# Row maxima turned by a full matmul and copied straight into the stacked queries

**Trace summary.** One profiled execution on the slowest core, in us unless ns is written; L12 is line 12 of the kernel. 1 busy time (PEld: TensorE's weight loads), 2 busy tenths in 40 slices (PEclk: granted clock), 3 DMA queues, 4 the chain that ended last, 5 costly groups with the idle time before them and its releaser, 6 DMA issues.

```text
span 177.8 us, 2954 instructions; the slowest of 8 cores (174.7 to 177.8 us)
## 1 busy us (share of the span) xinstructions
PE 150.0 (84%) x1112; PEld 95.7 (54%) x1112; DVE 90.3 (51%) x296; ACT 72.9 (41%) x136; POOL 37.7 (21%) x57
## 2 busy tenths in 40 slices
PE   0597983999999799779997797999887899999990
PEld 0235441867864355444243254355455589999980
DVE  0081458445558997665878934033695344121124
ACT  2049591743000455235557525451136148323320
POOL 8000074011463000349103606300200200000002
PEclk9999998599999999999999555599999999999998
DMA  5998000009999400000000000000000000000001
GB/s 117 242 311 291 3 0 4 0 11 322 303 321 390 180 0 4 0 0 0 2 1 7 0 1 4 1 0 4 0 0 0 0 0 6 0 0 0 4 0 30
DMA packets 2728, 11.36 MB, mean 64 GB/s; under 512 B 457, under 2 KB 1049, under 8 KB 2202
## 3 DMA queue, kind: packets, MB, share of 16 engines
q1 hardware_dynamic: 2570, 10.91, 18.7%
q10 hardware_dynamic: 144, 0.26, 0.8%
HBM read 11.02 MB, written 0.13 MB: 63 GB/s over the span
## 4 chain that ended last, share of the span: by engine, by line
PE 61%; DVE 20%; issue 5%; ACT 5%; POOL 4%; DMA 3%; POOLq 0%; DVEq 0%; ACTq 0%
PE bank L1399 9%; PE bank L1381 9%; PE bank L1264 4%; PE bank L970 4%; PE bank L965 3%; DMA w_in<-in_w_in 3%; DVE level_mem L848 3%; PE bank L1217 2%; POOL rstd L385 2%; PE bank L1037 2%; DVE x L660 2%; PE bank L1244 2%; POOL decay_mem L392 2%; DVE stats L649 2%; PE bank L1199 2%
## 5 line engine op out<-in xcount | busy, mean ns | idle before, releaser
L965 PE MATMUL bank<-warm 128*128 128x512 bf16 x91 | 24.0, 400 | 1.2 <-DVE bsuf L744 1.2
L385 POOL TENSOR_TENSOR rstd<-var,minus_half 128x2 f32<-128x2 f32 (+1 forms) x12 | 7.5, 624 | 77.4 <-DVE var L654 77.2
L442 ACT ACTIVATE level_mem<-bank 128x512 f32<-128x512 f32 (+2 forms) x30 | 12.6, 436 | 24.6 <-PE bank L1381 16.9
L848 DVE CUSTOM_DVE_ANT_0 level_mem<-bank,s_pack_sel 128x512 bf16<-128x512 f32 (+1 forms) x32 | 16.9, 554 | 7.7 <-PE bank L1217 7.7
L1399 PEld LDWEIGHTS bank<-experts,level_mem 128*128 128x128 f32 x144 | 18.6, 191 | 1.1 <-ACT level_mem L442 0.2
L1399 PE MATMUL bank<-experts,level_mem 128*128 128x128 f32 x144 | 18.9, 276 | 0.0
L1381 PE MATMUL bank<-x5T,experts 128*128 128x256 f32 x72 | 18.5, 382 | 0.0
L948 DVE SCALAR_TENSOR_TENSOR hq_mem<-bank,gates,hq_mem 128x128 f32<-128x128 f32 x16 | 5.6, 350 | 18.7 <-PE bank L1399 18.7
L442 ACT ACTIVATE decay_mem<-bank 128x896 f32<-128x896 f32 (+1 forms) x12 | 9.7, 821 | 10.6 <-PE bank L1244 9.7
L965 PEld LDWEIGHTS bank<-warm 128*128 128x128 bf16 x91 | 8.7, 102 | 9.9 <-DVE bsuf L744 1.3
L1381 PEld LDWEIGHTS bank<-x5T,experts 128*128 128x128 f32 x72 | 12.4, 191 | 1.5 <-ACT x5T L442 0.5
(11 more groups left out here) (254 smaller groups left out, 280.1 us busy)
## 6 DMA issues: line engine op xcount, KB each, us to landing
experts<-in_w SPq DMA_DIRECT2D x3, 1536.0 KB, 18.7
s_pack_sel<-in_pack_sel SPq DMA_DIRECT2D x1, 1712.0 KB, 10.1
s_pack_ffn<-in_pack_ffn SPq DMA_DIRECT2D x1, 768.0 KB, 10.9
s_pack_cross<-in_pack_cross SPq DMA_DIRECT2D x1, 748.0 KB, 12.8
s_pack_lev<-in_pack_lev SPq DMA_DIRECT2D x1, 576.0 KB, 8.6
s_pack_mem<-in_pack_mem SPq DMA_DIRECT2D x1, 576.0 KB, 13.4
s_pack_out<-in_pack_out SPq DMA_DIRECT2D x1, 384.0 KB, 11.5
s_pack_bc<-in_pack_bc SPq DMA_DIRECT2D x1, 320.0 KB, 7.2
```

The lines of the kernel that those rows point to most:

```text
L385: pool.tensor_tensor(rstd[:, k - 1, tt], var[:, k - 1, tt], minus_half[:, tt], ALU.pow).then_inc(rstd_ready[k - 1], 1)
L442: return nc.scalar.activation(out_, in_, func, **kw)
L848: last = V.tensor_tensor_reduce(out=masked_scores[:, n % 4, lo:lo + keys], in0=dst[:, lo:lo + keys], in1=tri_q[:, T - keys:], scale=1.0, s ...
L965: mmul(bank[free][:], warm[:, 0:P], warm[:], start=True, stop=True)
```

**Old kernel.**

| what | value |
|---|---|
| median of 3 runs | 180.76 us (178.94 to 181.9) |
| profiled execution, time | 179.56 us |
| its span on the slowest core | 177.8 us (cores 174.7 to 177.8) |
| PE busy | 150.0 us, 84% |
| DVE busy | 90.3 us, 51% |
| ACT busy | 72.9 us, 41% |
| chain that ended last | PE 61%, DVE 20%, issue 5%, ACT 5% |
| mean granted clock of PE, by core | 0.908 to 0.928 |

**Computes.**

```python
scores = jnp.einsum('bhqd,bhkd->bhqk', q, k) * hd ** (-0.5)
causal = jnp.tril(jnp.ones((t, t), dtype=bool))
scores = jnp.where(causal, scores, -jnp.inf)
weight = jax.nn.softmax(scores, axis=-1)
out = jnp.einsum('bhqk,bhkd->bhqd', weight, v)
```

**Change tried.** The parts of the maxima are written into a tile whose column is the row of the stack where they belong (rows 32 to 34 of each head's 51; the rows behind them move up by three). A matmul with the identity as the moving operand turns them for a whole pair and query tile, to 128 partitions, four matmuls a quad where there were two narrow turns. From there two copies, one for each head of the pairs, take the three rows into `stack_q`; both are ACT's, but in the last quad DVE makes the second. The DMA and `mT` are gone. Pairs are scored one quad behind their maxima, `weigh(0)` stands at the end of quad 2, three `keep_warm` matmuls stand in quad 2 and three in quad 3, and the first `keep_warm` of the end has four in place of six.

```diff
@@ -33,6 +33,7 @@
 NPAIR = H // 2
 QUADS = H // 4
 PARTS = 6
+MAX_ROW = 32
 LATER = 7 * OWN
 POOL_PAIRS = 6
 
@@ -191,8 +192,11 @@
         masked_scores = level_mem(0, [4, T], BF16)
         smax = sb("smax", [P, QUADS, NU, 2, 2])
         srest = sb("srest", [P, QUADS, NU, 2, 2])
-        sparts = sb("sparts", [P, QUADS, NU, 2, 3, 2], BF16)
-        mT = sb("mT", [12, QUADS, Q], BF16)
+        sparts = sb("sparts", [P, 2, NU, 2, P], BF16)
+
+        def max_part(g, i):
+            return sparts[:, g % 2].rearrange("p u r (s c) -> p u s r c", c=64)[:, :, :, :, MAX_ROW + i]
+
         prob = decay_mem(0, [4, 2, LATER])
         prob0 = hid_mem(0, [4, 2, Q])
         pvs = mix_mem(0, [2, Q])
@@ -328,8 +332,14 @@
                 engine.wait_ge(loaded[n], 16)
 
 
-        def at(par, extra=0):
-            return slice(64 * par, 64 * par + PARTS * HD + extra)
+        def at(par):
+            return slice(64 * par, 64 * par + PARTS * HD + 3)
+
+        def max_rows(par, g):
+            return stack_q[64 * par + MAX_ROW:64 * par + MAX_ROW + 3, 2 * g:2 * g + 2]
+
+        def turned_max(par):
+            return tiles(bank[1][64 * par + MAX_ROW:64 * par + MAX_ROW + 3], Q)
 
         def diagonals(n):
             slot = n % 4
@@ -353,12 +363,6 @@
             for e in range(0, SLICES, 3):
                 sp.dma_start(experts[:, e:e + 3], a["w12"][:, e:e + 3]).then_inc(experts_loaded, 16)
 
-            for g in range(QUADS):
-                sp.wait_ge(mT_sb, g + 1)
-                for par in range(2):
-                    base = 64 * par + PARTS * HD
-                    sp.dma_start(stack_q[base:base + 3, 2 * g:2 * g + 2, :],
-                                 mT[6 * par:6 * par + 6, g, :]).then_inc(appended, 16)
             for u in range(NU):
                 sp.wait_ge(x_ready[5], u + 1)
                 sp.dma_start(out[:, u], x6[:, u]).then_inc(stored, 16)
@@ -379,6 +383,7 @@
                 for hg in range(2):
                     pool.memset(vpad[:, :, 8 * hg + 4 * s:8 * hg + 4 * s + 4, 16 + s:17 + s], 1.0).then_inc(pool_set, 1)
             pool.memset(far[:], 0.0).then_inc(pool_set, 1)
+            pool.memset(sparts[:], 0.0).then_inc(pool_set, 1)
 
             def rstd_of(k, half, tt):
                 pool.wait_ge(var_ready[k - 1], half + 1)
@@ -565,9 +570,11 @@
                 act.wait_ge(q_ps, g + 1)
                 do(stack_q[:, 2 * g:2 * g + 2], tiles(bank[1], Q), ACT.Copy).then_inc(q_stacked, 1)
 
-            def maxima(g):
+            def maxima(g, *sides):
                 act.wait_ge(mT_ps, g + 1)
-                do(mT[:, g], bank[1][0:12].bitcast(BF16)[:, 0:Q], ACT.Copy).then_inc(mT_sb, 1)
+                for par in sides:
+                    last = do(max_rows(par, g), turned_max(par), ACT.Copy)
+                last.then_inc(appended, 1)
 
             def exponents(n):
                 if n >= 4:
@@ -584,19 +591,18 @@
                 if KEYS_BETWEEN[g]:
                     stacked_k(KEYS_BETWEEN[g][0])
                 if g >= 2:
-                    exponents(2 * (g - 2))
+                    exponents(2 * (g - 2) + 1)
                 if g >= 1:
-                    maxima(g - 1)
+                    maxima(g - 1, 0, 1)
                 if g + 1 < QUADS:
                     stacked_q(g + 1)
                 if KEYS_BETWEEN[g]:
                     stacked_k(KEYS_BETWEEN[g][1])
-                if g >= 2:
-                    exponents(2 * (g - 2) + 1)
+                if g >= 1:
+                    exponents(2 * (g - 1))
                 if KEYS_BETWEEN[g]:
                     stacked_k(KEYS_BETWEEN[g][2])
-            exponents(4)
-            maxima(3)
+            maxima(3, 0)
             exponents(5)
             act.wait_ge(pv_done, 2)
             do(pvs[:, 0], bank[7][:, 0:Q], ACT.Copy).then_inc(pvs_ready, 1)
@@ -851,26 +857,31 @@
                     last.then_inc(s_max, 1)
 
 
+            dve.wait_ge(pool_set, 11)
             row_maxima(0, 0, 6)
             for g in range(QUADS):
                 following = g + 1 < QUADS
                 dve.wait_ge(s_max, 6 * g + 6)
-                chain(V.tensor_copy(sparts[:, g, :, :, 0], smax[:, g]))
-                V.tensor_tensor(srest[:, g], smax[:, g], sparts[:, g, :, :, 0], ALU.subtract).then_inc(link, 1)
+                if g >= 2:
+                    dve.wait_ge(mT_ps, g - 1)
+                chain(V.tensor_copy(max_part(g, 0), smax[:, g]))
+                V.tensor_tensor(srest[:, g], smax[:, g], max_part(g, 0), ALU.subtract).then_inc(link, 1)
                 steps[0] += 1
                 if following:
                     row_maxima(g + 1, 0, 1)
                 dve.wait_ge(link, steps[0])
-                V.tensor_copy(sparts[:, g, :, :, 1], srest[:, g]).then_inc(link, 1)
+                V.tensor_copy(max_part(g, 1), srest[:, g]).then_inc(link, 1)
                 steps[0] += 1
                 if following:
                     row_maxima(g + 1, 1, 2)
                 dve.wait_ge(link, steps[0])
-                V.tensor_tensor(sparts[:, g, :, :, 2], srest[:, g], sparts[:, g, :, :, 1],
+                V.tensor_tensor(max_part(g, 2), srest[:, g], max_part(g, 1),
                                 ALU.subtract).then_inc(mp_ready, 1)
                 if following:
                     row_maxima(g + 1, 2, 6)
 
+            dve.wait_ge(mT_ps, QUADS)
+            V.tensor_copy(max_rows(1, 3), turned_max(1)).then_inc(mT_sb, 1)
             live = live_as(live_k)
             for n in range(POOL_PAIRS, NPAIR):
                 for i, diagonal in enumerate(diagonals(n)):
@@ -1193,7 +1204,7 @@
                 if g >= 1:
                     pe.wait_ge(q_stacked, g)
                 if g >= 2:
-                    pe.wait_ge(mT_sb, g - 1)
+                    pe.wait_ge(appended, g - 1)
                 for pr in range(2):
                     for i in range(3):
                         last = mmul(bank[1][:, pr * Q:(pr + 1) * Q], sel_q[:, 2 * g + pr, i], part[1][i][:],
@@ -1221,14 +1232,17 @@
             def maxima(g):
                 pe.wait_ge(q_stacked, g + 1)
                 pe.wait_ge(mp_ready, g + 1)
-                for u in range(NU):
-                    last = turn(bank[1][0:12].bitcast(BF16)[:, u * P:(u + 1) * P],
-                                sparts[:, g, u].rearrange("p r s a -> p (r s a)"), identb[:])
+                for pr in range(2):
+                    for u in range(NU):
+                        last = mmul(bank[1][:, pr * Q + u * P:pr * Q + (u + 1) * P], sparts[:, g % 2, u, pr], identb[:],
+                                    start=True, stop=True)
                 last.then_inc(mT_ps, 1)
 
 
             def turned_scores(n):
-                pe.wait_ge(appended, 32 * (n // 2) + 32)
+                pe.wait_ge(appended, n // 2 + 1)
+                if n // 2 == QUADS - 1:
+                    pe.wait_ge(mT_sb, 1)
                 if n >= 1:
                     pe.wait_ge(exp_done, 2 * n - 1)
                 for par, t in ((1, 1), (0, 1), (1, 2), (0, 0), (1, 3), (0, 2), (0, 3), (1, 0)):
@@ -1241,7 +1255,7 @@
                         dst = bank[6][:, par * Q:(par + 1) * Q]
                     else:
                         dst = bank[4 + par][:, (t - 1) * 3 * OWN:(t - 1) * 3 * OWN + w]
-                    last = mmul(dst, stack_k[at(par, 3), n, t * P:(t + 1) * P], stack_q[at(par, 3), n, t * OWN:Q],
+                    last = mmul(dst, stack_k[at(par), n, t * P:(t + 1) * P], stack_q[at(par), n, t * OWN:Q],
                                 start=True, stop=True)
                     if (par, t) == (0, 0):
                         last.then_inc(first_t0, 1)
@@ -1277,39 +1291,42 @@
                 scores(g, 0, 2)
                 if KEYS_BETWEEN[g]:
                     stack_keys(KEYS_BETWEEN[g][0])
-                if g == 2:
-                    pe.wait_ge(v_sb, 1)
                 if g >= 2:
-                    turned_scores(2 * (g - 2))
+                    turned_scores(2 * (g - 2) + 1)
                 scores(g, 2, 3)
+                if g >= 2:
+                    pe.wait_ge(k_stacked, NPAIR)
+                    keep_warm(3, 0)
                 if g >= 1:
                     maxima(g - 1)
                 scores(g, 3, 4)
                 if following:
                     stack_queries(g + 1)
-                else:
-                    weigh(0)
                 scores(g, 4, 5)
                 if KEYS_BETWEEN[g]:
                     stack_keys(KEYS_BETWEEN[g][1])
-                if g >= 2:
-                    turned_scores(2 * (g - 2) + 1)
+                if g == 1:
+                    pe.wait_ge(v_sb, 1)
+                if g >= 1:
+                    turned_scores(2 * (g - 1))
                 scores(g, 5, 6)
                 if KEYS_BETWEEN[g]:
                     stack_keys(KEYS_BETWEEN[g][2])
-            turned_scores(4)
+                if g == 2:
+                    weigh(0)
+            turned_scores(5)
+            weigh(1)
             pe.wait_ge(s_max, 6 * QUADS)
```

(17 more changed lines are left out.)

**Effect.** The kernel now needs 3.2% more time.

| | before | after |
|---|---|---|
| median | 180.25 us (178.94 to 181.9, 4 runs) | 185.31 us (184.83 to 186.75, 4 runs) |
| ratio after / before | | 1.032, 95% interval 1.022 to 1.041 |
| profiled execution | 179.56 us | 185.31 us |
| spans of its cores | 174.7 to 177.8 us | 178.4 to 183.5 us |
| mean granted clock, by core | 0.908 to 0.928 | 0.875 to 0.949 |

The kernel became slower by 3.2%. These are lines of the page of after (core 4): the span, DVE's line, the granted clock by slices, and two groups.

The account below looks back on a forecast made before the run. In quads 1 to 3 a loop of PE scores, DVE maxima and split, PE turn and ACT copy was taken as the bound. Savings of 6.1 us against 2.8 of costs gave -3.3, so 177.4 us, range 173.5 to 181.5.

Parts of the forecast that it names:

- The step that failed: Quads 2 and 3: denser PE holds the clock, so two turns of 5.83 us, 11.7 instead of 14.0, saving 2.3 us.
- The fillers in quads 2 and 3: Filler matmuls on PE in quads 2 and 3: help hold the clock, costing perhaps 0.3 us beyond PE's slack.
- The copies: Quads 1 and 2, ahead of the next queries: two copies replace one of 0.37 us, costing 2 x 0.83 = 1.7 us.
- Pair 0 in quad 1: Scoring pair 0 in quad 1 adds about 0.8 us, close to pair 6's 0.70.
- The end: Behind the last part: 6.1 us until pair 6 is scored become 2.3 at full clock, saving 3.8 us.
- The DMA: Before pair 6's scores: the DMA is not waited for, landed at 111.05 us, with pair 6 scored only at 114.80.
- The rival: Clock falls all the same; fillers, copies, extra scores at 0.50 outweigh gains: about 183 us; slower by over 2%: chance 0.08.

**Why the prediction was wrong.**

**Outcome.** Faster by 3.3 us was forecast, 177.4 us; it became slower, 185.31 us against 180.25, a ratio of 1.032 (1.022 to 1.041). A turn below is the time from the operation that writes the third part of one quad's maxima to the same operation of the next quad.

**The step that failed.** The prediction said that the fillers and earlier scores make PE denser where the clock fell, so that the clock holds and quads 2 and 3 take two turns of 5.83 us, 2.3 us less than before. The clock did not hold, it fell earlier. The quad before them, quad 1, grew from 5.83 to 9.0 us where its clock was full, and PE was idle for 2.5 us of it in place of 0.95 (core 6 after, core 3 before). The granted clock then fell in quad 1 on six of the eight cores and at the first scores of quad 2 on the other two, while before it had fallen in quad 2 on all. Quad 2 took 9.5 to 11.3 us instead of 6.7 to 8.1.

**The main cause of the outcome.** Two new waits in the loop, each of which brings the clock down to 1.2 GHz. The first is behind DVE's split of the maxima into parts: with pair 0 scored ahead of quad 1's last score step, POOL masks the exponents of pairs 0 and 1 just while DVE splits quad 1's maxima, and two casts of 0.17 us take 1.01 and 0.87. The split grew by 1.72 us, over half of the turn's 3.18, and PE waits 1.18 us behind it. The second is PE's wait for two copies of together 1.19 us ahead of the next queries, 1.05 us in place of 0.23. With the masks held back until the split is done, and with four fillers put into that second wait, the kernel came back to 0.998 of before (0.994 to 1.001). With only the fillers it stayed at 1.025, with only the masks held back at 1.026: there, in the profiled execution, seven cores ended by 177.3 us, and one, whose clock fell behind the copies and stayed down, at 182.5.

**What of the forecast holds.** With both waits gone the clock held through the scores of quads 2 and 3, and they took 7.0 and 4.6 us, 11.6 together: close to the 11.7 forecast for a clock that holds, though not as two equal turns. The kernel was still no faster than before, as quad 1 took 7.33 us in place of 5.83 and the end, from quad 3's last part to the multiplication that normalises the attention, 12.4 to 13.8 in place of 12.7 to 13.2.

**The fillers in quads 2 and 3.** They were to hold the clock. On four cores it had fallen before quad 2's fillers and on a fifth it fell as they began; on the other three, where it had come back, they ran at full clock, and it fell behind them in quad 2's wait for the copies. With the fillers left out the kernel took 1.023 of before (1.018 to 1.028): they cost about a microsecond, where 0.3 us was forecast (the intervals of the two ratios overlap), and are not the cause.

**The copies.** Costed at 0.83 us a quad for quads 1 and 2; at full clock DVE's wait behind them grew by 0.82. The size was right. That this wait also costs the clock was missed: with the copies alone, in the old order, seven of eight cores lost it in quad 1 and the kernel took 1.028 of before.

**Pair 0 in quad 1.** Costed at 0.8 us for PE's scores, it added 0.53 to DVE's wait. What it moves on another engine was missed. The trace of before had the evidence: in its quad 2 the first cast took 0.73 us and the last part 0.66, in place of 0.17 and 0.16, beside POOL's masks.

**The end.** From quad 3's last part to pair 6's scores 6.1 us were to become 2.3, and 3.8 were counted as saved. It took 2.5 on four cores of the changed kernel's profile and 3.9 to 4.0 on the other four, the one that ended last among them. But on that core the way from pair 6 to the multiplication that normalises the attention took 7.8 us in place of 7.0 (the last core of before), as weighing pairs 4 and 5 starts 1.49 us after pair 6's scores in place of 0.64 and now waits for POOL's mask of pair 5. So it saved 1.4 us in all at the end: the direction was right, the size less than half. Quad 3's turn fell as well, from 7.3 to 5.2 to 6.7. These gains are smaller than what quads 1 and 2 lost.

**The DMA.** The prediction said that nothing waits for the DMA which puts the maxima into the stack, and in the kernel before nothing did. In the new order it would be waited for: with the order changed alone, which took 1.023 of before, PE waited 0.79 us for it in quad 1.

**The rival.** The prediction named one way to the other side, that the clock falls all the same, with about 183 us; its reason, fillers and copies at half speed, was only part of it. That quad 1 would lose its clock was not foreseen.

**What to carry to other kernels.**

Moving work earlier also moves what it sets off on other engines: follow the moved work to its last consumer and lay its start against the operations that the loop waits for. In a loop without long waits, a microsecond more of waiting can cost several when the clock falls in it: here the two copies alone added 0.97 us to a turn at full clock, and the kernel took 1.028 of before, some 5 us. So cost each wait at both levels of the clock. With eight cores the slowest is the time: with the masks held back seven cores were good and one stayed at half clock, and the time, 1.026 of before, showed nothing of the gain.

**What the runs showed of the hardware.**

- A DVE cast from SBUF to SBUF of 128x8 elements took 1.01 us in place of 0.18 when POOL's mask of 1.00 us had begun 0.03 us ahead of it, and ended with it; a tensor_tensor with two SBUF inputs took 0.37 in place of 0.17. DVE's row maxima, which read PSUM and one SBUF tensor, kept their 0.68 us beside POOL. The Trainium skill, GPSIMD Engine Reference, section 1 (Specifications), says that GpSimd shares its SBUF interfaces with VectorE, with contention for DVE instructions in a 2-port mode or with two SBUF inputs. This trace agrees for the tensor_tensor (0.37 for 0.17) and the row maxima (0.68 as before); for the cast it agrees only if that runs in such a mode, which no trace here shows. That the masks are what makes the casts long, the run with the masks held back shows: 0.19 and 0.18 us.
- An ACT copy of 3 partitions x 512 took 0.60 us, as long as that of 128 x 512 (0.60): the few partitions made it no cheaper.
- The clock fell on single cores at different quads in the same execution, with the same instructions: in quad 1 on six cores of the changed kernel, at the first scores of quad 2 on two. All eight had the same wait of 1.05 us for the copies in quad 1; why one core keeps the clock in it and the next does not stays open.
